# Graph attention with residual norm: x turned by VectorE from a block load, rounding rest on GpSimd

### What is the reference?

```python
e_struct = jnp.einsum('bid,bjd,rd->bijr', hidden, hidden, a_rel)
e_time = jnp.einsum('bijt,rt->bijr', jnp.cos(A_interval[..., None] * time_w), t_rel)   # A_interval is adj
e = jax.nn.leaky_relu(e_struct + e_time, negative_slope=0.2)
sel = jnp.take_along_axis(e, jnp.clip(adj - 1, 0, 4)[..., None], axis=-1)[..., 0]
alpha = jax.nn.softmax(jnp.where((adj >= 1) & (adj <= 5), sel, NEG), axis=-1)
out = _layernorm(x + jnp.einsum('bij,bjd->bid', alpha, hidden), axis=-1)               # eps 1e-5
```

### What does the change do?

x of the elements 2 to 15 is loaded a second time, by four DMAs for each element, in such an order that 32 by 32 blocks lie where VectorE's block transposition, which turns each such block in its place, gives x with D on the partitions (in SBUF). ScalarE's `high` reads that tile instead of PSUM. `rest` moves from VectorE to GpSimd as two instructions, a multiplication by root_a and a subtraction, ahead of `signed` in GpSimd's order. TensorE's transposes of x stay for the elements 0 and 1 alone. The block load's rows are 128 bytes long, 2,048 of them for each element.

```diff
@@ -24,6 +24,7 @@
     XBUF = 6
     ADJBUF = 4
     YBUF = 4
+    BLOCKBUF = 3
     RING = 3
     LAST = B - 1
     WARM_UP = 4
@@ -49,6 +50,9 @@
     x_v = x.rearrange("b (t p) d -> b p t d", p=P)
     adj_v = adj.rearrange("b (t p) j -> b p t j", p=P)
     out_v = out.rearrange("b (t p) d -> b p t d", p=P)
+
+    SQ = 32
+    x_blocks = x.rearrange("b (g i) (c d) -> b c i g d", i=SQ, d=SQ)
 
     ctx = ExitStack()
     with ctx:
@@ -94,6 +98,9 @@
         x_sb = [sb(f"x_sb{k}", [P, NT, D], f32) for k in range(XBUF)]
         y_sb = [sb(f"y_sb{k}", [P, NT, D], f32) for k in range(YBUF)]
         lift_sb = [sb(f"lift_sb{k}", [P, N], f32) for k in range(RING)]
+        x_blk = [sb(f"x_blk{k}", [P, N // SQ, SQ], f32) for k in range(BLOCKBUF)]
+        xT_rooted = sb("xT_rooted", [P, N], f32)
+        xT_sb = [sb(f"xT_sb{k}", [P, N], f32) for k in range(2)]
 
         whole = [sb(f"whole{k}", [P, 2, N], f32) for k in range(2)]
         halves = [sb(f"halves{k}", [P, 4, N], f32r) for k in range(2)]
@@ -151,6 +158,10 @@
         t_in = sem("t_in")
         a_in = sem("a_in")
         x_in = [sem(f"x_in{k}") for k in range(XBUF)]
+        blk_in = [sem(f"blk_in{k}") for k in range(BLOCKBUF)]
+        turned = sem("turned")
+        rooted = sem("rooted")
+        first_rest_ready = sem("first_rest_ready")
         adj_in = [sem(f"adj_in{k}") for k in range(ADJBUF)]
         first_adj_in = [sem(f"first_adj_in{t}") for t in range(NT)]
         stored = [sem(f"stored{k}") for k in range(YBUF)]
@@ -249,6 +260,13 @@
                     sp.wait_ge(y_added, NT * (b - XBUF) + NT)
                 sp.dma_start(x_sb[k][:], x_v[b]).then_inc(x_in[k], 16)
 
+            def load_blocks(b):
+                k = b % BLOCKBUF
+                if b >= 2 + BLOCKBUF:
+                    sp.wait_ge(turned, b - BLOCKBUF - 1)
+                for c in range(D // SQ):
+                    sp.dma_start(x_blk[k][SQ * c:SQ * (c + 1)], x_blocks[b][c]).then_inc(blk_in[k], 16)
+
             def load_adj(b):
                 k = b % ADJBUF
                 if b >= ADJBUF:
@@ -274,10 +292,13 @@
             load_x(2)
             load_first_adj(3)
             load_adj(1)
+            load_blocks(2)
             load_x(3)
             load_adj(2)
+            load_blocks(3)
             load_x(4)
             load_adj(3)
+            load_blocks(4)
             load_x(5)
 
             for b in range(-2, B + 1):
@@ -287,6 +308,8 @@
                     load_adj(b + 5)
                 if XBUF <= b + 5 < B:
                     load_x(b + 5)
+                if 1 <= b < B - 4:
+                    load_blocks(b + 4)
 
             k = LAST % YBUF
             for lo, hi in ((0, 2), (2, 3), (3, 4)):
@@ -323,9 +346,25 @@
             pool.wait_ge(a_ready, 3)
             nc.gpsimd.tensor_tensor(root_0[:], a_abs[:], half[:], ALU.pow).then_inc(root_done, 1)
 
+            def rest(b):
+                k = b % 2
+                pool.wait_ge(turned, b - 1)
+                if b == 2:
+                    pool.wait_ge(root_ready, 1)
+                else:
+                    pool.wait_ge(rest_ready, b - 2)
+                nc.gpsimd.tensor_scalar(xT_rooted[:], xT_sb[k][:], root_a[:], 1.0, ALU.mult, ALU.mult).then_inc(rooted, 1)
+                pool.wait_ge(high_ready, b - 1)
+                pool.wait_ge(rooted, b - 1)
+                nc.gpsimd.tensor_tensor(halves[k][:, 1, :], xT_rooted[:], halves[k][:, 0, :],
+                                        ALU.subtract).then_inc(rest_ready, 1)
+
             def signed(b):
                 k = b % 2
-                pool.wait_ge(rest_ready, b)
+                if b == 1:
+                    pool.wait_ge(first_rest_ready, 1)
+                else:
+                    pool.wait_ge(rest_ready, b - 1)
                 nc.gpsimd.tensor_scalar(halves[k][:, 2:4, :], halves[k][:, 0:2, :], a_sign[:], 1.0,
                                         ALU.mult, ALU.mult).then_inc(signed_ready, 1)
 
@@ -353,6 +392,7 @@
             signed(1)
             for b in range(B):
                 if b + 2 < B:
+                    rest(b + 2)
                     signed(b + 2)
                 if b >= 1:
                     root_of_variance(b - 1)
@@ -391,8 +431,6 @@
 
             def transpose_x(b):
                 pe.wait_ge(x_in[b % XBUF], 16 * (b // XBUF) + 16)
-                if b >= 2:
-                    pe.wait_ge(rest_ready, b - 1)
                 for t in range(NT):
                     last = nc.tensor.transpose(xT_ps[:, t, :], x_sb[b % XBUF][:, t, :], ident[:])
                 last.then_inc(xT_done, 1)
@@ -470,8 +508,6 @@
                 score(b + 1, 0)
                 if b >= 1:
                     turn_back(b - 1)
-                if b + 2 < B:
-                    transpose_x(b + 2)
                 transpose_p(b, 1)
                 score(b + 1, 1)
                 transpose_p(b, 2)
@@ -539,13 +575,12 @@
 
             def high(b):
                 k = b % 2
-                act.wait_ge(xT_done, b + 2)
+                act.wait_ge(turned, b - 1)
                 if b == 2:
                     act.wait_ge(root_ready, 1)
                 if b >= 3:
                     act.wait_ge(score_done, NT * (b - 2) + NT)
-                nc.scalar.mul(halves[k][:, 0, :].rearrange("d (t p) -> d t p", t=NT), xT_ps[:],
-                              root_a[:]).then_inc(high_ready, 1)
+                nc.scalar.mul(halves[k][:, 0, :], xT_sb[k][:], root_a[:]).then_inc(high_ready, 1)
 
             def lift(b, t):
                 at = NT * b + t
@@ -750,15 +785,17 @@
                                                op0=ALU.add, op1=ALU.min,
                                                accum_out=low_all[:, at:at + 1]).then_inc(low_ready, 1)
 
-            def rest(b):
-                k = b % 2
-                if b == 1:
-                    dve.wait_ge(first_high_ready, 1)
-                else:
-                    dve.wait_ge(high_ready, b - 1)
-                nc.vector.scalar_tensor_tensor(halves[k][:, 1, :].rearrange("d (t p) -> d t p", t=NT), xT_ps[:],
-                                               root_a[:], halves[k][:, 0, :].rearrange("d (t p) -> d t p", t=NT),
-                                               ALU.mult, ALU.subtract).then_inc(rest_ready, 1)
+            def first_rest():
+                dve.wait_ge(first_high_ready, 1)
+                nc.vector.scalar_tensor_tensor(halves[1][:, 1, :].rearrange("d (t p) -> d t p", t=NT), xT_ps[:],
+                                               root_a[:], halves[1][:, 0, :].rearrange("d (t p) -> d t p", t=NT),
+                                               ALU.mult, ALU.subtract).then_inc(first_rest_ready, 1)
+
+            def turn_x(b):
+                dve.wait_ge(blk_in[b % BLOCKBUF], 64 * ((b - 2) // BLOCKBUF) + 64)
+                if b >= 4:
+                    dve.wait_ge(rest_ready, b - 3)
+                nc.vector.transpose(xT_sb[b % 2][:], x_blk[b % BLOCKBUF][:].rearrange("p g d -> p (g d)")).then_inc(turned, 1)
 
             def invert_sums(b):
                 dve.wait_ge(p_ready, NT * b + NT)
@@ -839,7 +876,7 @@
             first_high()
             dve.wait_ge(c_done, 1)
             nc.vector.tensor_scalar(c_lift[:], o_ps[:, 1, 0:1], LIFT / BIG, None, ALU.mult).then_inc(c_ready, 1)
-            rest(1)
+            first_rest()
             nc.vector.tensor_copy(c_rel[:], o_ps[:, 1, 0:R]).then_inc(c_ready, 1)
             for t in range(NT):
                 add_adj(0, t)
@@ -847,6 +884,8 @@
             for b in range(LAST):
                 add_adj(b + 1, 0)
                 add_score(b + 1, 0)
+                if b + 2 < B:
+                    turn_x(b + 2)
                 if b >= 1:
                     residual(b - 1)
                 invert_sums(b)
@@ -855,8 +894,6 @@
                     moments(b - 1)
                 add_adj(b + 1, 1)
                 add_score(b + 1, 1)
-                if b + 2 < B:
-                    rest(b + 2)
                 add_adj(b + 1, 2)
                 add_score(b + 1, 2)
                 add_adj(b + 1, 3)
```

### Where does the old version spend its time?

How to read it: one execution, slowest core, us unless ns; L and a number is a source line. 1 busy time by engine, 2 the same in 40 slices (tenths; PEclk the granted TensorE clock), 3 DMA queues, 4 the chain that set the end, 5 groups by cost and what they waited for, 6 DMA issues and landing times.

```text
span 158.4 us, 2904 instructions
## 1 busy us (share of the span) xinstructions
PE 149.4 (94%) x734; PEld 104.3 (66%) x734; DVE 139.3 (88%) x462; ACT 139.9 (88%) x296; POOL 83.3 (53%) x130
## 2 busy tenths in 40 slices
PE   5998999999999999999999999999999999999950
PEld 4635649495767758585867768584957668585940
DVE  5679597989898998989898999989898989989873
ACT  4569999999999999999999999999999999997750
POOL 2140030358373838567473849476583739388262
PEclk9999999999999999999999999999999999999996
DMA  5999958065553729284654649283650020202205
GB/s 140 299 376 364 363 183 264 7 229 168 161 191 123 258 84 313 72 262 136 193 188 108 244 92 313 66 298 99 213 184 0 9 63 2 66 4 66 66 0 143
DMA packets 25473, 25.39 MB, mean 160 GB/s; under 512 B 873, under 2 KB 17262, under 8 KB 25454
## 3 DMA queue, kind: packets, MB, share of 16 engines
q1 hardware_dynamic: 25424, 25.17, 49.8%
q10 hardware_dynamic: 30, 0.01, 0.0%
HBM read 20.98 MB, written 4.19 MB: 159 GB/s over the span
## 4 chain that ended last, share of the span: by engine, by line
PE 85%; DVE 5%; ACT 3%; POOL 2%; issue 2%; DMA 2%; ACTq 0%
PE oT_ps L432 30%; PE pT_ps L424 17%; PE ring L415 9%; PE ring L417 8%; PE ring L416 8%; PE o_ps L441 4%; PE xT_ps L397 4%; PE ring L411 3%; DMA a_rows<-in_L_gnn_a_rel_dram 2%; DVE e_sb L748 1%; ACT p_sb L563 1%; DVE lift_sb L740 1%; ACT lift_sb L555 1%; POOL rstd L350 1%; POOL rstd L338 1%
## 5 line engine op out<-in xcount | busy, mean ns | idle before, releaser
L740 DVE SCALAR_TENSOR_TENSOR lift_sb<-adj_sb,lift_sb 128x512 f32<-128x512 int32 x64 | 46.4, 725 | 9.2 <-ACT lift_sb L555 9.1
L432 PE MATMUL oT_ps<-pT_sb,x_sb 128*128 128x512 f32 x120 | 54.0, 593 | 0.0
L563 ACT ACTIVATE p_sb<-e_sb,low_all 128x512 f32<-128x512 f32 x64 | 46.6, 733 | 1.3 <-DVE low_all L748 1.3
L555 ACT ACTIVATE lift_sb<-ring,c_lift 128x512 f32<-128x512 f32 x63 | 44.0, 699 | 3.5 <-DVE c_lift L841 1.0
L748 DVE CUSTOM_DVE_ANT_0 e_sb<-ring,lift_sb 128x512 f32<-128x512 f32 x63 | 43.2, 686 | 1.7
L329 POOL TENSOR_SCALAR halves<-halves,a_sign 128x1024 fp32r<-128x1024 f32 x15 | 22.6, 1508 | 29.9 <-DVE halves L759 29.9
L424 PEld LDWEIGHTS pT_ps<-ident,p_sb 128*128 128x128 f32 x256 | 30.1, 141 | 12.4 <-ACT p_sb L563 5.4
L432 PEld LDWEIGHTS oT_ps<-pT_sb,x_sb 128*128 128x128 f32 x120 | 22.6, 189 | 23.1 <-issue 21.6
L571 ACT COPY pT_sb<-pT_ps 128x512 f32<-128x512 f32 x64 | 36.0, 589 | 1.7 <-PE pT_ps L424 1.7
L424 PE MATMUL pT_ps<-ident,p_sb 128*128 128x128 f32 x256 | 36.3, 273 | 0.7 <-ACT p_sb L563 0.6
L344 POOL TENSOR_SCALAR y_sb<-y_sb,neg_mean,rstd 128x128 f32<-128x128 f32 x56 | 30.3, 554 | 1.5
(11 more groups left out here) (98 smaller groups left out, 127.3 us busy)
## 6 DMA issues: line engine op xcount, KB each, us to landing
adj_sb<-in_adj_dram SPq DMA_DIRECT2D x15, 1024.0 KB, 5.5
x_sb<-in_x_dram SPq DMA_DIRECT2D x16, 256.0 KB, 5.8
out_dram<-y_sb SPq DMA_DIRECT2D x15, 256.0 KB, 2.3
adj_sb<-in_adj_dram SPq DMA_DIRECT2D x4, 256.0 KB, 5.3
out_dram<-y_sb SPq DMA_DIRECT2D x1, 128.0 KB, 2.4
out_dram<-y_sb SPq DMA_DIRECT2D x2, 64.0 KB, 1.9
w_rows<-in_L_gnn_time_w_dram ACTq DMA_DIRECT2D x1, 1.2 KB
a_rows<-in_L_gnn_a_rel_dram ACTq DMA_DIRECT2D x1, 2.5 KB
```

The source lines that it names most:

```text
L432: last = nc.tensor.matmul(oT_ps[:], x_sb[b % XBUF][:, c, :], pT_sb[b % 2][:, c, :, :], start=(c == 0), stop=(c == NT - 1))
L555: nc.scalar.activation(lift_sb[at % RING][:], score_bank(b, t), ACT.Relu, bias=c_lift[:], scale=LIFT).then_inc(lift_ready, 1)
L563: nc.scalar.activation(p_sb[k][:, t, :, :].rearrange("p c q -> p (c q)"), e_sb[k][:, t, :], ACT.Exp, bias=low_all[:, at:at + 1], scale=-1. ...
L740: nc.vector.scalar_tensor_tensor(lifted, adj_sb[b % ADJBUF][:, t, :], -1.0, lifted, ALU.add, ALU.add).then_inc(adj_added, 1)
```

### How long did it take before?

| | |
|---|---|
| time, median of 3 (lowest to highest) | 160.73 us (159.81 to 161.81) |
| profiled execution: its own time, span | 160.19 us, 158.4 us |
| TensorE matmul (PE) busy | 149.4 us, 94% of the span |
| VectorE (DVE) busy | 139.3 us, 88% |
| ScalarE (ACT) busy | 139.9 us, 88% |
| GpSimd (POOL) busy | 83.3 us, 53% |
| DMA queue q1 | 25,424 packets, 25.17 MB, 49.8% of the 16 engines' span |
| TensorE's granted clock | 0.991 of full speed |
| chain that ended last | PE 85%, DVE 5%, ACT 3%, POOL 2% |

### Did it help?

The edit cost 5.6% of the run time.

| | before | after |
|---|---|---|
| time, median of 4 | 161.27 us (159.81 to 162.06) | 169.43 us (168.56 to 171.14) |
| profiled execution: its own time, span | 160.19 us, 158.4 us | 171.14 us, 169.3 us |

The ratio is 1.0555, 95% interval 1.0498 to 1.0611: the change makes the kernel slower by 8 to 9 us (the medians differ by 8.2 us, 5.55% of 160.7 us are 8.9).

A forecast was written before the change was run, and what follows sets the result against it. The prediction took TensorE to bound the kernel before at 8.82 us per element. A GpSimd loop of 10.1 + 8.3 us for two elements, 9.2 us each, adds 0.35 us over 14, about 5 us: 166 us, range 158 to 184.

The forecast's parts named there:

- TensorE bounds the kernel before, and loses 0.44 us of transposes for each element: On TensorE: 8.82 us per element without gaps, 0.44 of it x transposes; relief at most 0.3 us per element, 4.3 us.
- ScalarE, busy for 28.94 of 30 us before, would set the next limit at 8.52 us: On ScalarE: 8.52 us as period, 156.5 us in all, if GpSimd's passes are short enough or the loop has slack.
- VectorE swaps one pass for another: On VectorE: one 512-wide pass is replaced by another.
- GpSimd's chain from moments to signed copies takes up to 8.3 us: In GpSimd's order: root, normalization, rest and signed copies, up to 8.3 us of a two-element loop, 9.2 us each.
- The way from a score to the moments is set by ScalarE's order: From a score to the moments behind it: about 10.1 us, set by ScalarE's order, the loop's other part.
- the sum: Over the loop of two elements: 10.1 + 8.3 us, 9.2 us each, about 5 us more over 14 elements.
- It costs 0.35 us more over 14 elements: Over 14 elements: the loop's 9.2 us each in place of 8.82, 0.35 us more, about 5 us in all.
- The block load may cost nearly as much a packet as 512 bytes, 33 ns, and 9.2 us an element: In the DMA queue: 128-byte packets nearly as slow as 512-byte ones, some 33 ns; 5.0 + 4.2 = 9.2 us per element.
- The long tail of the range: In the DMA queue: packets of 128 bytes at 50 ns, so an element needs 11.4 us of DMA.

### Why was the prediction right, and where it was off?

The main cause of the slower kernel: the remainder of the rounding now waits in GpSimd's program order behind the root and the normalization of another batch element, so the signed copies come 1.7 us late for TensorE at one score in every two elements, and the lateness goes round a loop: a late score makes VectorE's moments late, these GpSimd's root and normalization, and these the signed copies for another score, two elements on. One turn of it (read from 82.44 to 101.66 us, below the late turn) takes 19.2 us in place of the 17.65 of two elements before. Shown by putting the normalization behind the signed copies in the changed kernel, with all work and loads kept: 157.79 us instead of 169.43. With the remainder put back on VectorE and the rest of the change kept, it was 161.61 us; the same new order of GpSimd in the kernel before gave nothing, 160.93 us.

- *TensorE bounds the kernel before, and loses 0.44 us of transposes for each element.* Right, but not all of the 0.44 comes back. With the normalization behind the signed copies, from one variance pass to the next it is 8.63 us (94.62 - 85.99) against 8.82, times 14 some 2.7 us, and the kernel measured 157.79 us, 0.9789 of before. In the kernel as changed, none of it is seen, since TensorE's gaps cost more.
- *ScalarE, busy for 28.94 of 30 us before, would set the next limit at 8.52 us.* Not the limit that was met: in that run of 157.79 us ScalarE was busy for 28.52 of 30 us, VectorE for 29.51 and TensorE for 29.86. Eight transposes of the weights took 1.13 us in the chain that ended last, where the kernel before has 0.87, and so 0.26 of the 0.44 us is gone again. Why they do is not shown.
- *VectorE swaps one pass for another.* Right: the block transposition took 707 ns, the old rest 746.
- *GpSimd's chain from moments to signed copies takes up to 8.3 us (2.2 root, 2.19 normalization, 0.95 multiplication, 0.95 to 1.5 subtraction, 1.49 signed copies), and a score's way to the moments 10.1 us.* This loop was the right mechanism, the sizes were small: 8.8 and 10.4 us were measured, a turn of 19.2 in place of 18.4 us, 9.61 in place of 9.2 us for each element. The subtraction was the largest miss, 1.76 us in the late turn, then the multiplication, 1.17 us; the signed copies were shorter, 1.11 us. This is most of why 169.43 us came out and not 166. With all multiplications but the first left out, the turn was 1.0 us shorter and the kernel took 163.38 us.
- *The way from a score to the moments is set by ScalarE's order.* Wrong engine, near the right length. In the late turn VectorE waited for ScalarE once, until 84.22 us; from there to the end of the moments at 92.84 it worked without a gap, so 8.6 of the 10.4 us go by VectorE's own order.
- *Contention of GpSimd with VectorE was no term of the sum.* It should have been one. In the late turn the variance pass, the multiplication and the subtraction each began while VectorE's addition of adj ran and took 0.69, 1.17 and 1.76 us, where the shortest of the same passes took 0.19, 0.69 and 1.28: 1.5 of the turn's 19.2 us. Without them the turn would be near 17.7 us and the loss small. That is an estimate from rows and was not tried. Part of it stood unnamed in the sizes taken from the kernel before: there the signed copies took 1.49 us and the root's last pass 1.41, in the late turn 1.11 and 1.04. With the normalization behind the signed copies the variance pass, multiplication, subtraction and signed copies took 0.69, 0.69, 1.52 and 1.43 us, 4.3 us in place of 4.7, so most of what that order took off the turn is the normalization's 2.2 us, and up to 0.4 us is less contention on the way.
- *It costs 0.35 us more over 14 elements.* The difference of its own figures, 9.2 - 8.82, is 0.38 us, a slip of no weight. It was 0.79 us (9.61 - 8.82), but not over all of them: TensorE's first late score stands at 44 us of the 169 and the last at 140. Eleven elements at 0.79 us would make 8.7 us, near the measured difference.
- *The block load may cost nearly as much a packet as 512 bytes, 33 ns, and 9.2 us an element.* Twice too high: a packet of 128 bytes took 17 ns on average, 2,048 x 17 / 16 = 2.2 us for an element, not 4.2. Without the block load the changed kernel still took 169.7 us, and the load alone added to the kernel before left 160.1 us. The long tail of the range had no ground in the end. The Trainium skill, "DMA: Bandwidth & Descriptors", Specifications, puts the least size for the full rate at 512 bytes. The runs agree in direction: 128 bytes in 17 ns are 7.5 GB/s an engine, 2,048 bytes in 85 ns (16 engines at 385 GB/s) are 24. With the load alone added, the queue was busy for 69% of the span, so it had room.

### What carries over to other kernels?

Before work is moved to an engine with idle time, ask what stands ahead of it in that engine's program order and how late its reader can take it. GpSimd was idle for 47% of the span, and 2.5 us of new passes for each element (35.0 us in all) made the kernel 8 to 9 us slower, as they stood behind a normalization of 2.2 us that nobody was in a hurry for. With the normalization moved behind them the same passes cost nothing, and the change gained some 2% (1.3 to 2.9%). If a lateness comes back to its own start, add up one turn: the time for each element is the sum of the way round divided by the elements in it. Here the way spans two, and 1.0 us less on it (the multiplication left out) took the kernel from 169.43 to 163.38 us, about half a microsecond for each element.

### What did the runs show of the hardware?

VectorE and GpSimd hold each other up when VectorE's instruction has two inputs in SBUF, and either can lose. GpSimd's pass over 128 x 4 numbers (L374) took 0.69 us from 92.92 us on, while VectorE's addition of adj (L775, two inputs in SBUF) ran from 92.86 to 93.55; the same pass took 0.19 us while VectorE stood idle. Beside a VectorE instruction with one of its inputs in PSUM (L811, o_ps) the multiplication (L356) took 0.69 us, and 1.17 beside the addition of adj. In the timeline of the changed kernel:

```profile
21.48 1.28 POOL L359 TENSOR_TENSOR halves<-xT_rooted,halves 128x512 fp32r<-128x512 f32 x1 [1.55 <-ACT halves L583]
...
82.47 0.19 POOL L374 TENSOR_SCALAR var_eps<-mean_var 128x4 f32<-128x4 f32 x1
...
84.22 0.70 DVE L775 SCALAR_TENSOR_TENSOR lift_sb<-adj_sb,lift_sb 128x512 f32<-128x512 int32 x1 [2.52 <-ACT lift_sb L590]
...
86.20 1.09 DVE L811 SCALAR_TENSOR_TENSOR y_sb<-o_ps,inv_sum,x_sb 128x128 f32<-128x128 f32 x4
...
86.43 0.69 POOL L356 TENSOR_SCALAR xT_rooted<-xT_sb,root_a 128x512 f32<-128x512 f32 x1
...
87.28 0.66 DVE L775 SCALAR_TENSOR_TENSOR lift_sb<-adj_sb,lift_sb 128x512 f32<-128x512 int32 x1
...
87.55 1.53 POOL L359 TENSOR_TENSOR halves<-xT_rooted,halves 128x512 fp32r<-128x512 f32 x1 [0.43 <-ACT halves L583]
...
88.60 1.03 DVE L775 SCALAR_TENSOR_TENSOR lift_sb<-adj_sb,lift_sb 128x512 f32<-128x512 int32 x1
...
92.86 0.69 DVE L775 SCALAR_TENSOR_TENSOR lift_sb<-adj_sb,lift_sb 128x512 f32<-128x512 int32 x1
92.92 0.69 POOL L374 TENSOR_SCALAR var_eps<-mean_var 128x4 f32<-128x4 f32 x1 [2.30 <-DVE mean_var L826]
...
97.23 0.69 DVE L775 SCALAR_TENSOR_TENSOR lift_sb<-adj_sb,lift_sb 128x512 f32<-128x512 int32 x1
97.32 1.17 POOL L356 TENSOR_SCALAR xT_rooted<-xT_sb,root_a 128x512 f32<-128x512 f32 x1
...
98.57 0.69 DVE L775 SCALAR_TENSOR_TENSOR lift_sb<-adj_sb,lift_sb 128x512 f32<-128x512 int32 x1
98.63 1.76 POOL L359 TENSOR_TENSOR halves<-xT_rooted,halves 128x512 fp32r<-128x512 f32 x1
```

The two later subtractions began while such an addition ran: the one at 87.55 us had 0.39 us of it ahead (to 87.94), the one at 98.63 us 0.63 us (to 99.26). 1.53 - 0.39 and 1.76 - 0.63 are 1.14 and 1.13 us, the same length behind it. The shortest of the 14, at 21.48 us with only 0.03 us of an addition ahead (20.82 + 0.69 = 21.51), took 1.28 us, so a pass that waits gets some 0.15 us back. The other way round, VectorE's addition at 88.60 us met the subtraction begun at 87.55, which ended at 89.08; it took 1.03 us where others took 0.66 to 0.70. So the one that begins second stands until the first has ended, to within 0.15 us.

The Trainium skill, "SBUF — State Buffer", SBUF: two separate sides, describes the ports that the two share as a lock, kept by whichever starts first for its whole instruction, with a VectorE instruction of two SBUF inputs among those that take it. These rows agree, to within that 0.15 us. The Trainium skill, "GPSIMD Engine Reference", Elementwise, gives 4,497 ns for a GpSimd addition of two float32 inputs over 2,048 columns; a quarter is an estimated 1.12 us for 512. The subtraction of the same size took 1.28 us at its shortest here, 0.16 us more.

Over the whole kernel this costs VectorE little: its 64 additions of adj took 751 ns on average in place of 725, 1.7 us in all. With the normalization behind the signed copies they took 801 ns, and the kernel was the fastest of all, so a wait counts only where it lies on the way that sets the time.
